# Startup loads that convert to bf16 on the way, squares on ScalarE with one matmul for four pairs, and two masks read in the first stage

**Profiler page.** How to read it: one execution, slowest core, us unless ns; L and a number is a source line. 1 busy time by engine, 2 the same in 40 slices (tenths; PEclk the granted TensorE clock), 3 DMA queues, 4 the chain that set the end, 5 groups by cost and what they waited for, 6 DMA issues and landing times.

```text
span 1959.3 us, 27589 instructions; the slowest of 8 cores (1946.4 to 1959.3 us)
## 1 busy us (share of the span) xinstructions
PE 1887.7 (96%) x8828; PEld 853.4 (44%) x8828; DVE 1313.9 (67%) x2126; ACT 310.2 (16%) x349; POOL 347.6 (18%) x263
## 2 busy tenths in 40 slices
PE   3699988999999999999999999999999999999998
PEld 1244433444444444444444444444444444444443
DVE  3555678766676766676677666766767667667664
ACT  4445200111111111111111111111111111111110
POOL 0000312212211121122111211111111121111111
PEclk8899999999999999999999999999999999999999
DMA  8877665555445555444455554445555444445540
GB/s 237 258 204 225 168 177 181 171 147 147 135 139 157 162 154 154 154 141 129 151 162 161 151 155 148 133 136 156 165 152 161 151 145 134 140 152 162 160 151 33
DMA packets 103390, 308.58 MB, mean 157 GB/s; under 512 B 11728, under 2 KB 11984, under 8 KB 103248
## 3 DMA queue, kind: packets, MB, share of 16 engines
q1 hardware_dynamic: 65808, 239.37, 41.7%
q10 hardware_dynamic: 37440, 67.45, 11.1%
HBM read 273.21 MB, written 33.55 MB: 157 GB/s over the span
## 4 chain that ended last, share of the span: by engine, by line
PE 89%; DMA 5%; DVE 4%; issue 1%; ACT 1%; DVEq 0%; POOL 0%; ACTq 0%; POOLq 0%; SPq 0%
PE pb L421 41%; PE pb L434 40%; PE pb L348 3%; DMA ring<-wbp 2%; PE pb L392 1%; PE pb L357 1%; DMA ring<-wp 1%; DMA ring<-xa 1%; DVE pooled L625 1%; PE pb L364 1%; PE pb L363 1%; DVE sb L576 1%; DVE wbuf L650 0%; DVE sb L772 0%; DMA ring<-ap_ 0%
## 5 line engine op out<-in xcount | busy, mean ns | idle before, releaser
L421 PE MATMUL pb<-xn,wbuf 128*128 128x512 bf16 x4096 | 896.8, 380 | 4.9 <-DVE wbuf L650 4.9
L434 PE MATMUL pb<-xn,wbuf 128*128 128x512 bf16 x3712 | 821.8, 379 | 5.3 <-ACT wbuf L977 5.2
L421 PEld LDWEIGHTS pb<-xn,wbuf 128*128 128x128 bf16 x4096 | 399.0, 98 | 485.0 <-issue 13.8
L434 PEld LDWEIGHTS pb<-xn,wbuf 128*128 128x128 bf16 x3712 | 361.0, 98 | 437.6 <-issue 7.4
L576 DVE TENSOR_TENSOR sb<-wbuf 128x512 f32<-128x512 bf16 x256 | 230.0, 898 | 171.5 <-ACT wbuf L977 129.8
L1084 POOL TENSOR_TENSOR xres<-xres,gbuf 128x512 f32<-128x512 f32 x128 | 191.5, 1496 | 785.9 <-DVE gbuf L777 777.5
L1078 POOL TENSOR_TENSOR gbuf<-gbuf,rbc 128x512 f32<-128x512 f32 x128 | 152.6, 1195 | 822.4 <-ACT gbuf L996 822.4
L977 ACT CAST wbuf<-ring 128x1024 bf16<-128x1024 f32 x128 | 133.2, 1042 | 668.7 <-issue 497.5
L996 ACT ACTIVATE gbuf<-gbuf,cf_sb 128x512 f32<-128x512 f32 x128 | 91.5, 721 | 840.6 <-DVE gbuf L763 824.5
L579 DVE TENSOR_TENSOR sb<-sb 128x256 f32<-128x256 f32 x256 | 161.0, 629 | 28.8 <-DVE sb L576 2.8
L650 DVE TENSOR_TENSOR wbuf<-ring,texp 128x1024 bf16<-128x1024 f32 x128 | 157.1, 1228 | 9.3 <-DMA ring<-wp 8.5
(11 more groups left out here) (102 smaller groups left out, 423.3 us busy)
## 6 DMA issues: line engine op xcount, KB each, us to landing
ring<-wbp SPq DMA_DIRECT2D x128, 512.0 KB, 4.6
ring<-mkp SPq DMA_DIRECT2D x128, 512.0 KB, 4.8
ring<-wp SPq DMA_DIRECT2D x128, 512.0 KB, 4.6
ring<-xa SPq DMA_DIRECT2D x64, 512.0 KB, 6.0
xres<-xa ACTq DMA_DIRECT2D x128, 256.0 KB, 3.3
out<-xres ACTq DMA_DIRECT2D x128, 256.0 KB, 2.3
ring<-ap_ SPq DMA_DIRECT2D x4, 512.0 KB, 6.1
ring<-bp SPq DMA_DIRECT2D x4, 512.0 KB, 6.1
```

What stands on the lines that cost most here:

```text
L421: mm = eng.matmul(pb[g % 6][:], w[:, kc * 128:(kc + 1) * 128], xq(t, kc), start=kc == 0, stop=kc == NK - 1)
L434: eng.matmul(pb[g % 6][:], w[:, kc * 128:(kc + 1) * 128], xq(t, kc), start=kc == 0, stop=False)
```

**Old kernel.**

- time, median of 3 runs: 1959.77 us (1959.58 to 2017.22)
- the profiled execution: its own time / span in the profile: 1961.4 us / 1959.3 us
- TensorE busy: 1887.7 us (96%), 8828 matmuls
- VectorE, ScalarE, GpSimd busy: 1313.9, 310.2, 347.6 us
- read from HBM, mean rate: 273.21 MB, 157 GB/s with what is written
- last matmul of the statistics of t = 3, end of the first stage: starts at 207.5 us
- granted TensorE clock, mean of the slowest core: 0.987

**Task.**

```python
xn = (x - mean(x)) / sqrt(var(x) + 1e-5)                  # x: [2, 8192, 4096]
block_mask = mask.reshape(128, 32, 128, 32).sum((1, 3)) > 0
s = einsum('bsk,nk->bsn', xn, weight * repeat(block_mask))
y = einsum('bth,oh->bto', xn, W_base) + b_base
z = einsum('bth,erh->bter', xn, lora_A[active])           # 4 experts, r = 8
alpha = softmax(log(prior[active] + 1e-12) + (xn @ router_W.T + router_b)[active])
y = y + einsum('bteo,bte->bto', einsum('bter,eor->bteo', z, lora_B[active]) * 2, alpha)
out = x + s * silu(y)
```

**Patch.** x, the base weights of tiles 0 to 2 and the lora matrices no longer go through the ring: GpSimd issues transfers that read float32 and write bf16 right into xn, wbuf and ab, at most six of them in flight (cast_ld). ScalarE no longer converts them; it makes the squares instead, and VectorE adds them, four pairs into one 128x512 bf16 buffer, so that one matmul (sq_sum) takes the place of eight. The ring carries the router rows, masks and masked weights alone in the first stage: the masks of tiles 0 and 1 are reduced during t = 2 and 3, with a second half of pooled and texp. The order of tiles 0 to 2 after the first stage changes with it, and silu of t is done at the end of stage t + 1.

```diff
 NX = 3
 LZC = 40
-NQ = 4
+NC = 6
+NQ = 3
...
-    nc = bass.Bass("TRN2", target_bir_lowering=False, dynamic_dma_scratch_size=256)
+    nc = bass.Bass("TRN2", target_bir_lowering=False, dynamic_dma_scratch_size=1024)
...
-    sqb = [xres[0][:].bitcast(BF16), xres[1][:].bitcast(BF16),
-           gbuf[:, 3 * TB:4 * TB].bitcast(BF16), gbuf[:, 7 * TB:8 * TB].bitcast(BF16)]
+    sqb = [xres[0][:].bitcast(BF16), xres[1][:].bitcast(BF16), gbuf[:, 7 * TB:8 * TB].bitcast(BF16)]
+    sqa = gbuf[:, 3 * TB:4 * TB].bitcast(BF16)
...
+        eng.dma_start(out=ring[0][:, 0:512], in_=d_rp).then_inc(ring_ld[0], 16)
+        cast_done(eng, "x", 2, 0)
+        for q in range(4):
+            load_m(0, q)
+        cast_done(eng, "x", 3, 0)
+        for q in range(4):
+            load_m(1, q)
+        cast_done(eng, "x", 3, 13)
+        for q in range(4):
+            load_w(0, q)
+        for q in range(4):
+            load_w(1, q)
+        for q in range(4):
+            load_m(2, q)
+        for q in range(4):
+            load_w(2, q)
...
-        def sq_pair(t, j):
-            n = NP * t + j
-            eng.wait_ge(sq_d, n + 1)
-            eng.matmul(stat[:], lq, sqb[n % NQ][:, 0:512], start=False, stop=False)
-            eng.matmul(stat[:], lq, sqb[n % NQ][:, 512:1024], start=False, stop=j == NP - 1
+        def sq_sum(t, g):
+
+            n = 4 * t + g
+            eng.wait_ge(sa_d, 4 * n + 4)
+            eng.matmul(stat[:], lq, sqa[:, (n % 2) * TB:(n % 2 + 1) * TB], start=False, stop=g == 3
                        ).then_inc(sq_mm, 1)
 
...
-                if 3 <= j:
-                    sq_pair(t, j - 3)
+                if j in (5, 9, 13):
+                    sq_sum(t, j // 4 - 1)
...
+                if j == 14 and t == 3:
+                    mask_sum(0)
+                    mask_sum(1)
                 if j == 15:
                     stat_pair(t, 14)
-                    sq_pair(t, 13)
 
         stat_pair(3, 15)
-        sq_pair(3, 14)
-        sq_pair(3, 15)
-        mask_sum(0)
+        sq_sum(3, 3)
         s_chunks(0, 0, 0, 10)
-        eng.wait_ge(texp_d, 1)
+        eng.wait_ge(texp_d, 2)
         transposes(3)
         s_chunks(0, 0, 10, 20)
         bcast_mean(3)
         s_chunks(0, 0, 20, 32)
+        s_chunks(0, 1, 0, 4)
         bcast_rstd(3)
-        s_chunks(0, 1, 0, 16)
+        s_chunks(0, 1, 4, 20)
         zw_rows(3)
-        s_chunks(0, 1, 16, 28)
+        s_chunks(0, 1, 20, 32)
         lora_start(3)
-        s_chunks(0, 1, 28, 32)
...
-        s_chunks(0, 3, 0, 16)
-        mask_sum(1)
-        s_chunks(0, 3, 16, 32)
-        for i in (1, 2):
-            s_chunks(i, 0, 0, 32)
-            s_chunks(i, 1, 0, 16)
-            eng.wait_ge(texp_d, i + 1)
-            wsum(sum_s(i - 1), whi[:], wlo[:], 128)
-            s_chunks(i, 1, 16, 32)
-            s_chunks(i, 2, 0, 32)
-            s_chunks(i, 3, 0, 8)
-            if i == 1:
-                eng.wait_ge(ws_d, sum_s(0) + 1)
-                mask_sum(2)
-            s_chunks(i, 3, 8, 32)
+        s_chunks(0, 3, 0, 32)
+        s_chunks(1, 0, 0, 32)
+        wsum(sum_s(0), whi[:], wlo[:], 256)
+        s_chunks(1, 1, 0, 32)
+        s_chunks(1, 2, 0, 16)
+        eng.wait_ge(ws_d, sum_s(0) + 1)
+        mask_sum(2)
+        s_chunks(1, 2, 16, 32)
+        s_chunks(1, 3, 0, 32)
+        s_chunks(2, 0, 0, 32)
+        eng.wait_ge(texp_d, 3)
+        wsum(sum_s(1), whi[:], wlo[:], 256)
+        for t in range(1, NT):
+            s_chunks(2, t, 0, 32)
         eng.wait_ge(ws_d, sum_s(1) + 1)
-        wsum(sum_s(2), whi[:], wlo[:], 128)
+        wsum(sum_s(2), whi[:], wlo[:], 256)
         for i in range(NU, NN):
             for t in range(NT):
                 y_group(i, t)
...
-        def square(t, j):
+        def add_squares(t, j):
+
             n = NP * t + j
-            eng.wait_ge(ring_us[slot("x", t, j)], emptied("x", t, j))
-            if n >= NQ:
-                eng.wait_ge(sq_mm, n - NQ + 1)
-            v = xn[:, (t * NK + 2 * j) * TB:(t * NK + 2 * j + 2) * TB]
-            eng.tensor_tensor(sqb[n % NQ][:, 0:1024], v, v, ALU.mult).then_inc(sq_d, 1)
+            g = n // 4
+            a = sqa[:, (g % 2) * TB:(g % 2 + 1) * TB]
+            b = sqb[n % NQ]
+            eng.wait_ge(sq_d, n + 1)
+            if j % 4 == 0:
+                if g >= 2:
+                    eng.wait_ge(sq_mm, g - 1)
+                eng.tensor_tensor(a, b[:, 0:512], b[:, 512:1024], ALU.add).then_inc(sa_d, 1)
+            else:
+                eng.wait_ge(sa_d, n)
+                eng.tensor_tensor(a, a, b[:, 0:512], ALU.add).then_inc(sh_d, 1)
+                eng.wait_ge(sh_d, n - g)
+                eng.tensor_tensor(a, a, b[:, 512:1024], ALU.add).then_inc(sa_d, 1)
 
         T = misc[:].rearrange("p (c w) -> p c w", w=128)
-        v3 = vv[:].rearrange("p (c w) -> p c w", w=36)
...
-                if t == 3 and j >= 12:
-                    mask_red(0, j - 12)
+                if t >= 2 and j in (4, 7, 9, 10):
+                    mask_red(t - 2, (4, 7, 9, 10).index(j))
         texp_evac(0)
...
-        def cast_x(t, j):
-            n = pos["x", t, j]
-            eng.wait_ge(ring_ld[n % NR], filled("x", t, j))
-            o = (t * NK + 2 * j) * TB
-            eng.copy(xn[:, o:o + 1024], ring[n % NR][:]).then_inc(ring_us[n % NR], 1)
-
...
+        def square(t, j):
+            n = NP * t + j
+            cast_done(eng, "x", t, j)
+            if n >= NQ:
+                eng.wait_ge(sa_d, n - NQ + 1)
+            v = xn[:, (t * NK + 2 * j) * TB:(t * NK + 2 * j + 2) * TB]
+            eng.activation(sqb[n % NQ], v, AF.Square).then_inc(sq_d, 1)
...
+        def turn(n):
+            if n >= NC:
+                eng.wait_ge(cast_ld[n % NC], 16 * (n // NC))
+
+        def load_x(t, j):
+            n = cpos["x", t, j]
+            turn(n)
+            o = (t * NK + 2 * j) * TB
+            eng.dma_start(out=xn[:, o:o + 1024], in_=d_xa[t, j]).then_inc(cast_ld[n % NC], 16)
...
+        for q in range(4):
+            load_wb(0, q)
+            load_x(0, 4 * q)
+            load_wb(1, q)
+            load_x(0, 4 * q + 1)
+            load_wb(2, q)
+            load_x(0, 4 * q + 2)
+            load_x(0, 4 * q + 3)
+            if q == 0:
+                zero()
+            if q == 1:
+                for a in range(4):
+                    load_ab("a", d_ap, a)
+            if q == 2:
+                eng.wait_ge(lz_mm, 2)
+                for a in range(4):
+                    load_ab("b", d_bp, a)
+        for t in (1, 2, 3):
+            for j in range(NP):
+                load_x(t, j)
```

More of the change, by code:

```diff
@@ L34, in ring_positions, with put, masks, weights @@
 def ring_positions():
+    n = {("rp",): 0}
+    def put(*key):
+        n[key] = len(n)
+    def masks(i):
+        for q in range(4):
+            put("m", i, q)
+    def weights(i):
+        for q in range(4):
+            put("w", i, q)
+    masks(0)
+    masks(1)
+    weights(0)
+    weights(1)
+    masks(2)
+    weights(2)
+    for i in range(NU, NN):
+        for q in range(4):
+            put("wb", i, q)
+            if i > NU:
+                put("m", i, q)
+        if i == NU:
+            masks(i)
+        weights(i)
+    return n
+def cast_positions():
     n = {}
@@ L174, in build_program @@
     t1 = sb[:, 0:144]
+    fin0 = 11 * TB
+    vv = gbuf[:, fin0:fin0 + 144]
+    lr = gbuf[:, fin0 + 144:fin0 + 160]
+    lg = gbuf[:, fin0 + 160:fin0 + 176]
+    dd = gbuf[:, fin0 + 176:fin0 + 192]
+    ex = gbuf[:, fin0 + 192:fin0 + 208]
+    al = gbuf[:, fin0 + 208:fin0 + 224]
+    zwt = gbuf[:, fin0 + 256:fin0 + 320].bitcast(BF16)
     S = lambda name: E(nc.semaphore(name))
@@ L179, in build_program @@
     ring_ld = [S(f"ring{j}_landed") for j in range(NR)]
+    cast_ld = [S(f"cast{j}_landed") for j in range(NC)]
     ring_us = [S(f"ring{j}_consumed") for j in range(NR)]
@@ L192, in build_program @@
     sq_d = S("square_done")
+    sa_d = S("squares_added")
+    sh_d = S("half_added")
     sq_mm = S("square_mm_done")
@@ L216, in build_program @@
     pos = ring_positions()
+    cpos = cast_positions()
     def slot(*key):
@@ L293, in load_m @@
                           ).then_inc(ring_ld[n % NR], 16)
[L295 to L299, removed]
-        for q in range(4):
[L302 to L325, removed]
+        eng.dma_start(out=ring[0][:, 0:512], in_=d_rp).then_inc(ring_ld[0], 16)
+        cast_done(eng, "x", 2, 0)
+        for q in range(4):
+            load_m(0, q)
[9 more added lines that the diff above has]
+            load_m(2, q)
+        for q in range(4):
+            load_w(2, q)
         for i in range(NU, NN):
@@ L328, in sync_program @@
                 load_wb(i, q)
-                load_m(i, q)
+                if i > NU:
+                    load_m(i, q)
+            if i == NU:
+                for q in range(4):
+                    load_m(i, q)
             for q in range(4):
@@ L457, in tensor_program @@
             if j >= 10:
```

(157 more changed lines are left out.)

81 lines of the change are left out of this document (27 added, 54 removed).

**Predicted.** Where the change acts, transfers were taken to bound the kernel up to 80 us, TensorE behind that. Sum: 1960 - 23.5 (matmuls) - 7 (loads) - 5 (masks and order) + 8 (given back), about 1932 us, range 1905 to 1980.

**Outcome.** The edit saved 1.6% of the run time.

| | before | changed |
|---|---|---|
| median | 1960.62 us | 1928.76 us |
| ratio, with its 95% interval | | 0.9835 (0.982 to 0.9851) |
| the profiled execution: time / span | 1961.4 / 1959.3 us | 1930.11 / 1928.5 us |
| TensorE busy, matmuls | 1887.7 us, 8828 | 1864.9 us, 8716 |

The change took 32 us off the time. In some executions of either kernel the cores of one die run longer at a lower granted clock (2182.34 us was one of the changed kernel's five), and the ratios leave these out. The span fell by 30.8 us, of which 22.8 is TensorE's busy time, 112 matmuls fewer, and 8 its idle time (71.6 to 63.6 us). That split is not yet the cause: a matmul that goes can leave a wait behind.

What follows compares the result with a forecast made beforehand.

Steps and rivals of the forecast that it cites:

- Loads: First stage up to 80 us: TensorE's 40.7 us of waits for loads shrink by 5 to 10 us, 7 counted.
- Matmuls: Sums of squares in the first stage: 112 matmuls fewer at 0.21 us each, worth 23.5 us, nearly all on the path.
- Given back: x of t = 1 to 3 and masks needing 280 GB/s, VectorE near TensorE's pace: 8 us lost for both.
- Masks and order: Behind the first stage: early masks and order of tiles 0 to 2 take 5 of 7.8 and 4.9 us waits.
- The strongest way to the other side: First stage: converting transfers read at 190 GB/s, 253 us instead of 208, near 2000 us; slower by over 2% 0.12.

**Why the prediction was right in its time, and where its terms were wrong.**

The forecast was 1932 us, 1928.76 was measured. The gain, in the means of the eight cores, is 28.8 us of span, and no single part made it: 8.1 us come ahead of the transposes of the first column tile's statistics, 10.9 us from there to the end of the first stage, 9.8 us behind it. The main causes, each shown by a run: one matmul in place of eight for the squares (without it the changed kernel took 1940.62 us, 12 us more, 10.1 by the traces), the two early masks with the new order of the first tiles (with the old order it took 1940.05 us, 9.4 us more by the traces), and the converting transfers with six in flight (made alone, 7.8 us by the traces and 5.4 by the medians).

**Loads, forecast to bring 5 to 10 us, 7 in the sum: size right, reason incomplete.** The forecast had a ring buffer wait for a conversion before it could be loaded again, and left out that six transfers may now be in flight where the ring had four buffers. With the converting transfers alone and six in flight the transposes came 7.8 us earlier; with four in flight they came at 95.9 us against 95.6 before, though nothing waited for a conversion (the trace of the slowest of its executions). The reads from 20 to 80 us were 316 GB/s with six, 274 with four, 272 by the ring of four. The wait for conversions was real all the same: transfers on the ring landed in 6.2 us and kept some 3.2 in flight (an estimate from their count), four converting ones took 6.9 us and kept some 3.6. By the medians four in flight still gained 3.3 us and six 5.4. So the number in flight is a part of the gain, 2 to 4 us by the times and 8 by the traces, and whether the conversions had the rest is open.

**Matmuls, 112 removed, forecast 23.5 us "nearly all on the path": this is the step that was mis-sized.** TensorE's busy time did fall by 22.8 us, but with the 112 matmuls put back the end of the first stage came only 8.4 us later. The 28 ahead of the transposes of the first column tile stood in waits for loads that stayed, and gave 0.4 us (up to 2.5 by the other kernels' traces) of their 6. The 84 behind them, 18.1 us by their pace, gave 8.0. The row that would have told of the 28 is the wait of 40.7 us for loads in the stretch up to 80 us: where an engine waits, less work for it is more waiting.

**Given back, forecast 8 us: 10.1 us, and for other reasons in part.** The 10.1 us are what the 84 matmuls did not bring, 18.1 less 8.0: 7.1 us of idle time of TensorE, and 3.0 us by which its matmuls took longer at a granted clock of 0.97, where the kernel without the sums had 1.00. The forecast had no term for that clock. The reasons that it named were transfers that do not keep up in t = 1 to 3 and VectorE. Transfers did keep up: from 80 us on the profiled core of the changed kernel shows no wait of TensorE for a load. (The forecast asked 280 GB/s for 29 MB in 100 us; that is 290, a little above the best row of before, 285.) Of VectorE two things were found: 4.1 us went to the operation that stood still for 7 us while GpSimd made six products right behind its last issue of a load (moving them brought it back, 1.8 us as idle time and 2.3 as clock), and 4.7 us to its load in the last 25 us of the stage (leaving 48 of the 112 additions out brought it back; VectorE had been busy 24.1 of 26 us there). The additions alone are not that load: they are 0.74 us for each pair where the square was 0.69, and the eight mask reductions of 1.21 us, of which the kernel before had four, stand beside them. The remaining 1.3 us are nearly all idle time of TensorE that was still there, 1.2 us; no run took it away.

**Masks and order, forecast 5 us: 9.4 us as a run, 12.7 by the stretches, another term that was mis-sized.** From the first masked matmul to tile 3 the stretch fell from 98.3 to 91.0 us, behind tile 3 by another 2.5, and 2.9 us came at the end of the first stage, where the kernel without the sums, early masks included, needs 109.5 us against 112.4. There the kernel before waited 0.6 us for the mask of tile 0 and 1.9 us for its masked weight; the forecast had TensorE never idle up to the end of the stage. The forecast took the two waits it had listed, for the split sums and for the masked weight, and left out the one for the conversion of tile 3's weight on ScalarE, 5.2 us in the profiled core, which is gone with the earlier place of that conversion.

So the total came out in part by luck, by terms that missed in opposite directions: matmuls less what was given back 15.5 us forecast and 8.4 measured, masks and order 5 forecast and some 9 to 13 measured. The strongest way to the other side, converting transfers that read at 190 GB/s, did not come about: they read at 316.

**What to carry to other kernels.**

Price a removed instruction only in the stretches where its engine is never idle, and ask there which engine is next; with squares summed ahead of the matmul, VectorE was next in the last column tile. An idle time that is put into a busy stretch can cost twice, as a wait and as a lower granted clock behind it (1.8 and 2.3 us here). When a load stream changes its path, count the transfers in flight on both paths, and how long each takes to land, before crediting the new path: the ring held 3.2 in flight and read 272 GB/s, the new path 5.5 and 316. Work queued on the engine that issues the loads started in one burst here when the last load was issued; look at what else reads SBUF at that moment.

**What the runs showed of the hardware that was not expected.**

Transfers that convert float32 to bf16, at most four in flight, read as much as the ring of four with plain ones, 274 and 272 GB/s from 20 to 80 us, and more with six, 316. One of them took longer to land than a plain one, 6.9 against 6.2 us, with an estimated 3.6 and 3.2 in flight; a comparison at the same number in flight was not made.

VectorE stood still for six GpSimd products, not for one. The Trainium skill, page "SBUF — State Buffer", section "SBUF: two separate sides", says that a VectorE operation with two SBUF inputs and a GpSimd operation that reads SBUF exclude each other for one whole instruction. With the six products moved some 7 us behind the last issue the trace agrees: each addition takes about one product of 1.2 us. With the burst directly behind a transfer's issue it goes further than the page: 6.92 to 7.58 us on the eight cores, all six. And the hold begins ahead of the first product. On every core of the changed kernel the held operation started while the last issue of 0.53 us ran; on core 2 it was one of four numbers for each partition, 0.16 us long elsewhere, which started 0.37 us ahead of the first product and took 7.10 us. Operations of the same lines that started during an earlier issue, with no product behind it, kept their 0.16, 0.42 and 0.69 us. A burst of three behind the last issue, in the kernel with the old order of masks, shows the same in small (core 3): the operation with a PSUM input keeps its 0.75 us, the one with two SBUF inputs, 0.69 us long elsewhere, ends behind the last product.

```profile
138.32 0.53 POOL L1078 DMA_DIRECT2D xn<-xa  x1 [1.30 <-DMA xn<-xa]
138.86 3.38 POOL L1054 TENSOR_TENSOR gbuf<-gbuf,rbc 128x512 f32<-128x512 f32 x3
139.92 0.75 DVE L750 SCALAR_TENSOR_TENSOR gbuf<-mbc,wbs,pb 128x512 f32<-128x512 bf16 x1 [1.79 <-PE pb L376]
140.77 2.03 DVE L754 TENSOR_TENSOR gbuf<-gbuf,rbc 128x512 f32<-128x512 f32 x1
```

The eight cores of that kernel show both starts: on six the held operation began inside the burst, as here, on two during the issue ahead of it (4.05 and 3.88 us long), and each was held to the burst's end. Why a burst right behind an issue holds VectorE throughout and a later one only product by product is open: no run kept the moment and changed the gap alone.
